# The incidence square as three bfloat16 products, and TensorE's short work in two blocks

### Which function is being tuned?

```python
def hypergraph_conv(x, adj, W, b):
    H = (adj != 0).astype(x.dtype)
    w = adj.reshape(N, -1)[:, :C]            # first row of adj
    xw = einsum('ncd,hd->nch', x, W)
    Dn = 1 / einsum('nce,ne->nc', H, w)      # 0 where the sum is 0
    Be = 1 / H.sum(axis=1)                   # 0 where the sum is 0
    m = Be[:, :, None] * einsum('nce,nch->neh', H, xw)
    return Dn[:, :, None] * einsum('nce,neh->nch', H, m) + b

h = relu(hypergraph_conv(x, adj, W1, b1))    # 256 -> 512
h = layer_norm(h, gamma, beta)
y = hypergraph_conv(h, adj, W2, b2)          # 512 -> 256
out = layer_norm(x + (y + x))
```

### What does the change do?

H^T is kept in bfloat16. From the fourth group on, B^-1 is split into three bfloat16 parts, by four operations of 128x4 on GpSimd; GpSimd weighs H^T by B^-1 into bfloat16 (the high part), ScalarE weighs it by the two rests, one operation for each graph and rest; and the square is three bfloat16 products a graph. The first three groups keep one float32 product a graph. The low half of v moves from GpSimd to VectorE. In the loop TensorE's order is changed: `turn_squares`, `square_incidence` and `sums` stand together between `second` and the next `hidden`, and the two `make_u` and `turn_incidence` stand together. The turned squares go to the free columns of `ps_v`; `sum_squares` moves into the next iteration, and so does `normalise`.

```diff
-        inc_t = sb("inc_t", [P, 2, G4, P])
-        inc_t_bf = sb("inc_t_bf", [P, G4, P], BF16)
+        inc_t_bf = sb("inc_t_bf", [P, 2, G4, P], BF16)
+        inv_bf = sb("inv_bf", [P, 2, G4], BF16)
+        inv_rest = sb("inv_rest", [P, 2, G4])
-        edge_inc = sb("edge_inc", [P, 2, G4, P])
+        edge_inc = sb("edge_inc", [P, 2, 3, G4, P], BF16)
...
+        def in_parts(k, off):
+            return not (isinstance(k, int) and grp(k, off) < 3)
...
+        def turned_squares(k, off):
+            if isinstance(k, int) and grp(k, off) == GROUPS - 1:
+                return ps_adj[:, :].rearrange("p (j i) -> p j i", i=P)
+            return ps_v[:, :, 512 - P:512]
...
 # GpSimd
+            def split_inverses(k, off):
...
+                rest = inv[:, 0:G4]
+                for i in range(2):
...
+                    nc.gpsimd.tensor_tensor(inv_bf[:, i], rest, ones_sq[:, 0:G4], ALU.mult).then_inc(inv_split, 1)
+                    wait(pool, inv_split, 4 * (g - 3) + 2 * i + 1)
+                    nc.gpsimd.tensor_tensor(inv_rest[:, i], rest, inv_bf[:, i], ALU.subtract).then_inc(inv_split, 1)
+                    rest = inv_rest[:, i]
+
+            def weigh_high(k, off):
...
+                nc.gpsimd.tensor_tensor(edge_inc[:, p, 0], inc_t_bf[:, p],
+                                        inv[:, 0:G4].unsqueeze(2).broadcast_to([P, G4, P]), ALU.mult
+                                        ).then_inc(edge_high_ready, 1)
...
             def iteration(k, off, first, last):
+                residual(k, off, 0)
                 h_scale(k, off - 1, (0, 1))
-                if exists(k, off + 3):
-                    edge_columns(k, off + 3)
-                if exists(k, off + 2):
-                    weigh_edges(k, off + 2)
-                residual(k, off, 0)
-                low_v(k, off - 1, 0)
-                low_v(k, off - 1, 1)
                 residual(k, off, 1)
+                if exists(k, off + 2):
+                    split_inverses(k, off + 2)
+                    weigh_high(k, off + 2)
                 add_pair(k, off, 0)
                 add_pair(k, off, 1)
                 add_squares(k, off)
                 z_scale(k, off - 1, (0, 1))
-                if not last:
-                    low_at(k, off + 1)
+                if exists(k, off + 3):
+                    edge_columns(k, off + 3)
+                low_at(k, off + 1)
...
 # ScalarE
+            def weigh_edges(k, off):
...
+                    for part in (1, 2):
+                        for j in range(G4):
+                            last = nc.scalar.activation(edge_inc[:, p, part, j], inc_t_bf[:, p, j], ACT.Copy,
+                                                        scale=inv_rest[:, part - 1, j:j + 1])
...
             def iteration(k, off, first, last):
+                if not (isinstance(k, int) and grp(k, off) < 2):
+                    normalise(k, off - 2)
                 h_block(k, off, 0)
                 h_block(k, off, 1)
                 v_high(k, off - 1, 0)
                 h_high(k, off, 0)
+                h_block(k, off, 2)
                 v_high(k, off - 1, 1)
-                h_block(k, off, 2)
                 h_block(k, off, 3)
                 h_high(k, off, 1)
                 square(k, off, 0)
                 square(k, off, 1)
-                if exists(k, off + 3):
-                    copy_inc_t_bf(k, off + 3)
-                for db in range(DB):
-                    u_high(k, off + 1, db)
+                u_high(k, off + 1, 0)
                 if exists(k, off + 3):
                     copy_inc_t(k, off + 3)
-                if not last:
-                    at_high(k, off + 1)
-                normalise(k, off - 1)
+                u_high(k, off + 1, 1)
+                at_high(k, off + 1)
+                if exists(k, off + 2):
+                    weigh_edges(k, off + 2)
...
 # VectorE (low_v as it was on GpSimd)
             def iteration(k, off, first, last):
-                h_variance(k, off - 1, (0, 1))
+                sum_squares(k, off - 1)
+                h_means(k, off - 1, (0, 1))
+                h_variances(k, off - 1, (0, 1))
+                if exists(k, off + 3):
+                    incidence(k, off + 3)
+                scale_at(k, off + 1)
+                v_rows(k, off - 1, 0)
+                if exists(k, off + 2):
+                    read_sums(k, off + 2)
+                v_rows(k, off - 1, 1)
                 if exists(k, off + 2):
                     inverses(k, off + 2)
-                if exists(k, off + 3):
-                    incidence(k, off + 3)
-                v_rows(k, off - 1, 0)
-                v_rows(k, off - 1, 1)
-                if not last:
-                    scale_at(k, off + 1)
+                low_v(k, off - 1, 0)
                 h_low(k, off, 0)
                 z_rows(k, off - 1, 0)
+                low_v(k, off - 1, 1)
+                h_low(k, off, 1)
                 z_moments(k, off - 1, 0)
-                h_low(k, off, 1)
                 z_rows(k, off - 1, 1)
+                u_low(k, off + 1, 0)
                 z_moments(k, off - 1, 1)
                 z_variances(k, off - 1, 0)
                 z_variances(k, off - 1, 1)
-                if not last:
-                    u_low(k, off + 1, 0)
-                    u_low(k, off + 1, 1)
-                sum_squares(k, off)
+                u_low(k, off + 1, 1)
                 z_shifts(k, off - 1)
...
 # TensorE
             def square_incidence(k, off):
...
                 for j in range(G4):
-                    last = nc.tensor.matmul(bank[:, j * P:(j + 1) * P], inc_t[:, p, j], edge_inc[:, p, j],
-                                            start=True, stop=True)
+                    if in_parts(k, off):
+                        for part in range(3):
+                            last = nc.tensor.matmul(ps_adj[:, j * P:(j + 1) * P], inc_t_bf[:, p, j],
+                                                    edge_inc[:, p, part, j], start=(part == 0), stop=(part == 2))
+                    else:
+                        last = nc.tensor.matmul(ps_adj[:, j * P:(j + 1) * P], whole(k, off, 0)[:, j],
+                                                whole(k, off, 1)[:, j], start=True, stop=True)
...
             def iteration(k, off, first, last):
+                square_incidence(k, off + 1)
                 if exists(k, off + 2):
                     sums(k, off + 2)
-                hidden(k, off, 0)
-                hidden(k, off, 1)
-                if not last:
-                    square_incidence(k, off + 1)
-                hidden(k, off, 2)
-                hidden(k, off, 3)
+                for hb in range(HB):
+                    hidden(k, off, hb)
                 mix(k, off - 1, 0)
                 mix(k, off - 1, 1)
-                if not last:
-                    make_u(k, off + 1, 0)
+                make_u(k, off + 1, 0)
+                make_u(k, off + 1, 1)
+                if exists(k, off + 3):
+                    turn_incidence(k, off + 3)
                 second(k, off, 0, (0,))
-                if not last:
-                    make_u(k, off + 1, 1)
-                second(k, off, 0, (1,))
                 mix(k, off - 1, 2)
                 mix(k, off - 1, 3)
-                if exists(k, off + 3):
-                    turn_incidence(k, off + 3)
-                second(k, off, 0, (2,))
+                second(k, off, 0, (1, 2))
                 second(k, off, 1)
                 second(k, off, 2)
+                second(k, off, 3)
                 turn_squares(k, off)
-                second(k, off, 3)
```

More of the change, by code:

```diff
@@ L236, in over_groups, with turned_inc, whole, sums_bank @@
                     iteration(k, off, False, k == PAIRS - 1 and off == 1)
-        def adj_bank(k, off):
+        def turned_inc(k, off):
             return ps_y if isinstance(k, int) and grp(k, off) == 1 else ps_adj
-        def turned_bank(k, off):
-            return ps_y if isinstance(k, int) and grp(k, off) == 0 else ps_adj
+        def in_parts(k, off):
+            return not (isinstance(k, int) and grp(k, off) < 3)
+        def whole(k, off, i):
+            g = grp(k, off)
+            home = h_sq[:, 2 * g + i] if g < 2 else z_sb[:, 2 * i:2 * i + 2].rearrange("p a d -> p (a d)")
+            return home.rearrange("p (j i) -> p j i", i=P)
+        def sums_bank(k, off):
+            return ps_adj if isinstance(k, int) and grp(k, off) == 0 else ps_y
+        def turned_squares(k, off):
+            if isinstance(k, int) and grp(k, off) == GROUPS - 1:
+                return ps_adj[:, :].rearrange("p (j i) -> p j i", i=P)
+            return ps_v[:, :, 512 - P:512]
         def u_bank(k, off, db):
@@ L425, in _ @@
             weigh_edges(0, 1)
+            pool.wait_ge(w2_centring, 2 + DB)
             weigh_rows(beta_all, beta_in, w2_beta, t_prep)
@@ L499, in square, with copy_inc_t @@
                 nc.scalar.activation(h_sq[:, two], h_sb[:, two], ACT.Square).then_inc(sq_ready, 1)
```

(115 more changed lines are left out.)

91 lines of the change are left out of this document (49 added, 42 removed).

### What does the profiler show before the change?

One profiled execution on the slowest core, in us unless ns is written; L12 is line 12 of the kernel. 1 busy time (PEld: TensorE's weight loads), 2 busy tenths in 40 slices (PEclk: granted clock), 3 DMA queues, 4 the chain that ended last, 5 costly groups with the idle time before them and its releaser, 6 DMA issues. The chain is left out here.

```text
span 562.9 us, 13325 instructions
## 1 busy us (share of the span) xinstructions
PE 546.0 (97%) x4016; PEld 498.7 (89%) x4016; DVE 460.6 (82%) x987; ACT 390.2 (69%) x612; POOL 493.3 (88%) x434
## 2 busy tenths in 40 slices
PE   8899999999999999999999999999999999999983
PEld 7789999899999999999999999999999999999962
DVE  3978888888888888888888888888888888887865
ACT  4756678677668776667877766877676777676661
POOL 3689999999999999999999999999999999998862
PEclk9999999999999999999999999999999999999997
DMA  8133244233234322333323323423323332232112
GB/s 250 45 77 109 81 114 112 57 101 103 75 112 112 84 84 93 95 91 112 105 63 102 104 75 112 112 69 83 109 88 99 112 92 76 76 94 58 39 37 75
DMA packets 60744, 51.85 MB, mean 92 GB/s; under 512 B 6452, under 2 KB 56376, under 8 KB 60728
## 3 DMA queue, kind: packets, MB, share of 16 engines
q1 hardware_dynamic: 60728, 51.65, 31.8%
HBM read 34.80 MB, written 16.84 MB: 92 GB/s over the span
## 5 line engine op out<-in xcount | busy, mean ns | idle before, releaser
L1012 PE MATMUL ps_v<-w_hi,h_hi 128*128 128x258 f32 x512 | 141.2, 298 | 0.3 <-ACT h_hi L494 0.3
L536 ACT ACTIVATE out_sb<-z_sb,z_shift,z_rstd 128x256 f32<-128x256 f32 x124 | 64.5, 590 | 103.6 <-DVE z_shift L740 103.6
L1012 PE MATMUL ps_v<-w_lo,h_hi 128*128 128x256 f32 x512 | 133.2, 282 | 0.0
L376 POOL TENSOR_TENSOR sq_pair<-h_sq 128x512 f32<-128x512 f32 x64 | 109.6, 1731 | 9.3 <-ACT h_sq L499 8.9
L677 DVE TENSOR_TENSOR h_lo<-h_sb,h_hi 128x1024 fp32r<-128x1024 f32 x64 | 110.4, 1725 | 4.2 <-ACT h_hi L494 1.8
L360 POOL TENSOR_TENSOR v_lo<-v_sb,v_hi 128x512 fp32r<-128x512 f32 x61 | 106.8, 1770 | 1.3 <-ACT v_hi L523 1.3
L976 PE MATMUL hid<-u_hi,w_hi 128*128 128x512 f32 x256 | 107.0, 418 | 0.4 <-ACT h_sb L486 0.4
L1012 PE MATMUL ps_v<-w_hi,h_lo 128*128 128x258 f32 x512 | 105.9, 288 | 0.5 <-DVE h_lo L677 0.5
L976 PE MATMUL hid<-u_hi,w_lo 128*128 128x512 f32 x256 | 100.9, 394 | 0.0
L1012 PEld LDWEIGHTS ps_v<-w_hi,h_hi 128*128 128x128 f32 x512 | 97.5, 190 | 0.8 <-ACT h_hi L494 0.5
L1012 PEld LDWEIGHTS ps_v<-w_lo,h_hi 128*128 128x128 f32 x512 | 96.9, 189 | 0.0
(11 more groups left out here) (132 smaller groups left out, 1078.3 us busy)
## 6 DMA issues: line engine op xcount, KB each, us to landing
x_sb<-in_x SPq DMA_DIRECT2D x32, 512.0 KB, 3.6
out<-out_sb SPq DMA_DIRECT2D x31, 512.0 KB, 3.4
adj_sb<-in_adj SPq DMA_DIRECT2D x32, 256.0 KB, 3.7
d_inv_all<-d_inv_rows SPq DMA_DIRECT2D x30, 256.0 KB, 3.6
w_rows<-in_L_gnn_W SPq DMA_DIRECT2D x2, 512.0 KB, 5.2
out<-out_sb SPq DMA_DIRECT2D x2, 256.0 KB, 2.1
d_inv_rows<-d_inv SPq DMA_DIRECT2D x30, 2.0 KB, 3.4
gamma_all<-in_L_gnn_gamma SPq DMA_DIRECT2D x1, 256.0 KB, 8.0
```

The lines of the kernel that those rows point to most:

```text
L376: nc.gpsimd.tensor_tensor(sq_pair[:, i], h_sq[:, 2 * i], h_sq[:, 2 * i + 1], ALU.add).then_inc(pair_ready, 1)
L536: nc.scalar.activation(out_sb[:, p, b], z_sb[:, b], ACT.Identity, scale=z_rstd[:, b:b + 1], bias=z_shift[:, b:b + 1]).then_inc(out_ready, 1)
L1012: last = nc.tensor.matmul(ps_v[:, b, 0:n], h[:, hb, nodes_b], w[:, hb, 0:n], start=(piece == 0 and i == 0), stop=(piece == 2 and i == 1))
```

### How long did it take before?

| | before |
|---|---|
| median of 3 runs | 563.72 us (563.66 to 563.75) |
| the profiled execution's own time | 565.05 us, its span 562.9 us |
| granted TensorE clock, mean | 0.993 of full speed |
| busy, share of the span | TensorE 97%, VectorE 82%, ScalarE 69%, GpSimd 88% |
| one group in the loop (from the square at 254.19 us to that at 270.91 us) | 16.72 us |
| low half of v on GpSimd, 61 operations of 128x512 | 1770 ns each, 106.8 us in all |
| H^T weighed on GpSimd, 128x512 float32, between 200 and 345 us | 1035 ns each |
| turned squares on TensorE, at 249.15 us | next product starts 0.41 us later |

### What happened to the run time?

Run time stayed within half a per cent, up by 0.34%.

The changed kernel takes 566.57 us (median of 14 runs, 565.56 to 568.33), the kernel before, on the same chip, 564.84 us (14 runs, 563.66 to 565.59). The ratio is 1.0034, 95% interval 1.0023 to 1.0046: slower by about a third of a per cent. The span of the profiled execution is 564.1 us, where that of before is 562.9.

What follows compares the result with a forecast made beforehand. TensorE was taken to bound the middle of the kernel; 0.5 us saved a group over some 28 groups made 14 us, giving 549 to 550 us. With 2 us off for waits, 552 us was predicted, range 546 to 560.

Steps and rivals of the forecast that it cites:

- TensorE bounds the middle: Between 200 and 345 us TensorE is busy 144.92 of 145 us, so shortening its program shortens the time.
- Four returns from a block of another kind fewer: TensorE's loop: two returns a group instead of six, each about 0.08 us, saving about 0.33 us a group.
- the sum: TensorE's savings from fewer returns and the bfloat16 square together: 0.5 us of 16.7 a group.
- The square, 0.81 to 0.63 us: TensorE's square of a group: twelve bfloat16 products replace four float32 ones, saving 0.18 us.
- The low half of v on VectorE: Two operations taken from GpSimd cost VectorE up to 1.76 us a group, 16.0 in all; about 15.3 expected.
- the strongest way to the other side: VectorE becomes the bound: 17.0 us a group with waits, ending near 572 us; chance of any slower result 0.13.
- A few tenths of a microsecond of waiting before the mix in some groups: Before the mix: the squares' sum starts v's chain only after v's last product; 2 us taken off the gain.

Runs made afterwards that it cites:

- the inverses later: Changed kernel, but VectorE takes the low half of v's first two rows before the three small operations on the sums: 566.05 us, ratio 1.003 to the kernel before.

### Why was the prediction wrong?

**The main cause.** The loop gained nothing: 16.68 us a group where it had been 16.66. TensorE's program did become 0.58 us shorter, and a new wait of 0.60 us for the first low half of v took it back in nearly every group, because v comes late. The largest part of that delay is one operation of four elements a partition on VectorE: the variance, `h_raw`, lies between the squares and v, and took 1081 ns instead of 164, since it ended each time only with GpSimd's addition of the residual. With nothing changed but that addition, moved behind the root of the variance, `h_raw` took 164 ns, the first mix 0.98 us instead of 1.31 (0.71 is its time without a wait), and the kernel 556.96 us instead of 566.57. Of the small loss that was measured, about 0.9 us is traced to the start: with its order put back the ratio to the kernel before was 1.0007 (0.9997 to 1.0017), not 1.0034.

**TensorE bounds the middle, and what shortens its program shortens the time as long as nothing else takes over.** Right in the main for the kernel before, though TensorE lost 0.12 us a group there that no list of waits shows: the turned squares started 0.25 us behind the last product, 0.06 us after GpSimd had summed the squares; in the changed kernel they start 0.12 us behind. The condition failed. Not another engine's load took over but a chain through VectorE, GpSimd and ScalarE, of which none was busy for more than 123.01 of 145 us.

**Four returns from a block of another kind fewer, 0.33 us.** The reading was wrong for the blocks of u: putting both halves and the incidence together in the kernel before left the group at 16.66 us. The 0.08 us behind a float32 block is that block's own tail. The size of the sum, 0.5 us predicted and 0.58 found, came out near by luck, for the terms are others. From one start to the next the second layer's products took 0.38 us less a group (0.12 of it the wait for the squares, the rest mostly such tails), the hidden layer 0.215 and the square 0.14, while u took 0.16 more.

**The square, 0.81 to 0.63 us.** Three bfloat16 products a graph took 0.67 us.

**The low half of v on VectorE, up to 1.76 us a group, 16.0 us busy in all.** Two operations of 0.85 us on average, as the bound said, but VectorE's busy time stayed at 122.5 of 145 us, 14.1 us a group where about 15.3 was expected: the low half of h fell from 1.76 to 1.36 us on average and the shift of the last norm from 1.24 to 0.16. Less of GpSimd's work stood beside them. With the last norm's statistics shortened by 0.86 us a group the time was 566.87 us, so that load was not the bound, and the strongest way to the other side, 572 us with VectorE full, wasn't what happened.

**A few tenths of a microsecond of waiting before the mix in some groups, 2 us.** This is the step that failed. The place was right; the size was 0.60 us in nearly all groups, some 17 us over 28. The chain could have been added up; the sums that follow are read in one group of each kernel. From the turned squares to the first product that reads the low half of v, TensorE's program had 8.96 us in the kernel before (249.15 to 258.11); with the squares behind the whole second layer it has 7.09 (252.73 to 259.82, had the product not waited). The chain in between took 8.33 us before and 7.45 in the changed kernel (252.73 to 260.18), though the first low half of v itself fell from 1.30 to 0.69 us (the 1770 ns before are the mean of two unlike halves). Of the 7.45 us, 0.80 are the time for which GpSimd's addition held `h_raw` up. Without that the chain would take an estimated 6.65 us and be in time. With the residual's addition moved away from `h_raw` it took 7.23 us and was still late, because the addition now held up `safe`, a maximum taken over eight sums a partition that also stands in the chain, for 0.56 us. With the low half of v moved ahead of `safe` as well, the first mix took 0.734 us, close to the 0.71 us that it takes without a wait; then the low half of h came late, its second operation 2.06 us long beside GpSimd's weighing of H^T, and the kernel took 558.09 us.

**What was not in the sum.** The start: ScalarE's copies of the turned incidence were put ahead of u's high part, and the first hidden product began 1.37 us later. With that order put back about 0.9 us of it came back. In a change that wins nothing in the loop, that is enough to set the sign.

**The hold by GpSimd.** `h_raw` reads two operands from SBUF, and took 1081 ns beside GpSimd's addition and 164 ns without it; `mean_sq`, which reads one operand from PSUM, took 0.16 us at 254.23, while the same addition was running. The Trainium skill, page "SBUF — State Buffer", section "Who interferes with whom", says that a VectorE instruction with two SBUF inputs contends with a GpSimd instruction that reads SBUF, and that the order of issue decides which of the two is blocked. The trace agrees: `h_raw` was issued second, and ended at 255.44, the addition at 255.42. The kernel before showed the same already, on the last norm's shift, 128x4: it took 1238 ns and ended in each of nine groups 0.02 us behind GpSimd's low half of A^T, which had started 0.06 to 0.07 us ahead of it.

### What carries over to other kernels?

When a full engine's program is made shorter, add up the chain by which its own result comes back to it (here squares, variance, root, v, low half) and compare it with the work that the engine has in between; here the other engines were busy for 83 to 85% of the time, and that said nothing about the chain. When a VectorE operation on four elements takes a microsecond, look at what GpSimd does at that moment: in these runs it was being held. Moving GpSimd's operation helps only as far as it doesn't come to stand beside another operation of the same chain. And price a block on TensorE from start to start in both surroundings, for what looks like the cost of a return can be the block's own tail.

### What was not expected of the hardware?

The hidden layer's 24 products took 5.77 us a group in the kernel before and 5.55 in the changed one, with the same operands' shapes and the same granted clock of 1.00. At most 0.08 us of it is the tail of the square, which no longer stands between them; for the other 0.13 us no run here gives a cause.

A hold on VectorE moves with the order of issue. With the inverses later, `h_raw` started 0.04 to 0.07 us ahead of GpSimd's addition in five of nine groups and took 164 ns; there the next operation, `h_var`, was held instead and took about 1.1 us, where it had taken 170 ns. With the residual later, `safe`, on eight elements, rose from 161 to 761 ns. Both read only one operand from SBUF, so in these runs a hold came without a second SBUF input too. It costs time only where something waits behind it: a held `h_var` delayed v, and a held `safe` the low half of v.
